# PE's main loop rolled up over two staged eights that GpSimd copies

## The chip, the cores and the metric

The kernel runs on one core of a Trainium2 chip. The metric is the device time of one execution in microseconds (us); the median of the runs shown counts. A core has five engines with a program each: TensorE (PE) multiplies, VectorE (DVE) and ScalarE (ACT) do elementwise work and read PSUM, GpSimd (POOL) does elementwise work in SBUF, SyncE (SP) issues transfers. They meet only at semaphores. Sixteen DMA engines move data between HBM and SBUF; here SP issues the loads of x (queue q1) and ACT the stores (queue q10). All data are float32.

## The reference

For each of the 128 samples `b`, with `x[b]` of 64 channels by 1024 columns:

```python
h = gelu(embedding @ W0 + b0)
h = gelu(h @ W1 + b1)
att = softmax(h @ W2 + b2)                      # 128 x 8
agg_w = einsum('bk,koi->boi', att, weight)      # a 64 x 64 matrix per sample
agg_b = att @ bias_k                            # 64 per sample
out = x + einsum('boi,bih->boh', agg_w, x) + agg_b[:, :, None]
```

x is 33.55 MB and so is the output; all else is small. So nearly all of the traffic is x in and out once, and nearly all of the arithmetic is one 64x64 by 64x1024 product per sample.

## The kernel before

Four samples are a *quad*: 128 partitions hold (sample, half the channels), and two channel rows of 1024 columns lie side by side in each, so a quad is one 1 MB transfer with 8 KB per partition. Two quads are an *eight*, and there are 16 eights (`EIGHTS`). `ring` in SBUF has ten slots (`SLOTS`), each of one eight.

A front part of some 27 us computes the attention, mixes the weights (`mix`, line 291) and writes them as block matrices into `blocks` (lines 171 to 175 on ACT, 244 to 252 on DVE). The block matrices have the identity added, so that the product gives `x + agg_w x` at once.

The main part has a loop over the eights on each engine, written out in full by Python, with no branch on the chip:

- SP (lines 121 to 132) loads eight `n` into slot `n % 10`. From `n = 9` on it first waits until the two stores of eight `n - 9` have landed.
- PE (lines 314 to 333) waits for `x_in` of the slot, and does two halves (`ro`), each of 16 calls of matmul; in the trace a call is two MATMUL and two LDWEIGHTS instructions, so 64 instructions make a half, 128 an eight. Weights come from `blocks`, data from `ring`, results go to the four banks of PSUM of that half. Before a half it waits until DVE and ACT have emptied the same banks of the eight before (`straight_added`, `crossed_added`).
- DVE (lines 255 to 259) adds the bias to the first quad's rows, and ACT (lines 178 to 186) to the second quad's, the latter in two pieces that swap partition halves. Both write into `ring` at `out_slot(n)`, which is `(n - 1) % 10`: not the slot that PE reads but the one before it, whose x PE has done with.
- ACT then issues the two stores of the eight (lines 187 to 192). At the end it waits for the last ten eights' stores.

POOL has only the front part (lines 134 to 147) and is idle afterwards. The order of the work is that of each engine's program; no planner takes part.

Of the kernel before, what the change touches and what calls it, by code (L numbers as in the profile page):

```python
# [5 lines left out]
def cond_resid_kernel(nc, x, cond, w0, b0, w1, b1, w2, b2, weight, bias_k, out):  # L6

    fp32 = mybir.dt.float32
    ALU = mybir.AluOpType
# [3 lines left out]
    B, C, H = x.shape  # L13
    K = weight.shape[0]
    P = 2 * C
    BANK = 512
    NB = 8
    HB = H // BANK
    Q = C // 2
    T = P // Q  # L20
    QUADS = B // T
    EIGHTS = QUADS // 2
    SLOTS = 10
    TR = 4
    TG = P // TR // K
    SETS = 2
# [6 lines left out]
    out_quads = out.rearrange("(g t) (q r) h -> g (t q) (r h)", t=T, r=2)  # L33

    ctx = ExitStack()
    with ctx:  # L36
        def sb(name, shape):
            return ctx.enter_context(nc.sbuf_tensor(name, shape, fp32))

        def sem(name):  # L40
            return ctx.enter_context(nc.semaphore(name))


        ring = sb("ring", [P, SLOTS, 2, 2, H])

        blocks = sb("blocks", [P, QUADS, 2, 2, 2, Q])
        wsets = sb("wsets", [P, SETS, 2 * C])
        wturned = sb("wturned", [P, SETS, 2, 2, Q])
# [13 lines left out]
        sample_eyes = sb("sample_eyes", [P, 2, Q])  # L62
        cond_t = sb("cond_t", [P, B])
        h1_t = sb("h1_t", [P, B])
        h2_t = sb("h2_t", [P, B])
        neg_max = sb("neg_max", [B, 1])
        exps = sb("exps", [B, K])
        exp_sum = sb("exp_sum", [B, 1])
# [28 lines left out]
        sample_eyes_ready = sem("sample_eyes_ready")  # L97
        bias_widened, bias_summed, bias_ready = sem("bias_widened"), sem("bias_summed"), sem("bias_ready")
        same_mixed, cross_mixed = sem("same_mixed"), sem("cross_mixed")
        blocks_same, blocks_cross = sem("blocks_same"), sem("blocks_cross")  # L100
        multiplied = sem("multiplied")
        straight_added, crossed_added = sem("straight_added"), sem("crossed_added")

        block = ctx.enter_context(nc.Block())

# [8 lines left out]
        def out_rows(ro, j):  # L114

            return psum[:, (2 * ro + j) * H:(2 * ro + j + 1) * H]

        def out_slot(n):
            return (n - 1) % SLOTS

        @block.sync
        def _(sp):
            for n in range(EIGHTS):
                if n >= SLOTS - 1:

                    before = n - (SLOTS - 1)
                    sp.wait_ge(stored[before % SLOTS], 32 * (before // SLOTS + 1))
                for j in range(2):
                    sp.dma_start(ring[:, n % SLOTS, j, :, :], x_quads[2 * n + j]).then_inc(x_in[n % SLOTS], 16)
                    if n == 0 and j == 0:  # L130
                        sp.dma_start(w1_sb[:], w1).then_inc(w1_in, 16)
                        sp.dma_start(w2_sb[:], w2).then_inc(w2_in, 16)

        @block.gpsimd
        def _(pool):
            nc.gpsimd.memset(identity[:], 0.0).then_inc(identity_zeroed, 1)  # L136
            pool.wait_ge(identity_zeroed, 1)
            nc.gpsimd.affine_select(out=identity[:], in_=identity[:], compare_op=ALU.not_equal, fill=1.0, base=0,  # L138
                                    pattern=[[-1, P]], channel_multiplier=1).then_inc(identity_ready, 1)
            pool.wait_ge(wsets_in, 16)  # L140
            nc.gpsimd.tensor_copy(wturned[:].rearrange("p s o i q -> p (s o) i q"),
                                  wsets[:].rearrange("p s (o q i) -> p (s o) i q", o=2, i=2)).then_inc(wsets_turned, 1)
            pool.wait_ge(bias_sets_in, 16)
            for r in range(2):
                last = nc.gpsimd.tensor_copy(bias_wide[:, r, :, :], bias_sets[:].rearrange("k (q r) -> k r q", r=2)  # L145
                                             [:, r:r + 1, :].to_broadcast([K, T, Q]))
            last.then_inc(bias_widened, 1)

        @block.scalar
        def _(act):  # L150
            act.dma_start(cond_sb[:], cond).then_inc(cond_in, 16)
            act.dma_start(w0_sb[:], w0).then_inc(w0_in, 16)
            act.dma_start(b0_sb[:], b0.rearrange("(a p) -> a p", a=1)).then_inc(w0_in, 16)
            act.dma_start(b1_sb[:], b1.rearrange("(a p) -> a p", a=1)).then_inc(w1_in, 16)
            act.dma_start(b2_sb[:], b2.rearrange("(a k) -> a k", a=1)).then_inc(w2_in, 16)
            act.dma_start(wsets[:].rearrange("p s m -> p (s m)"),
                          weight.rearrange("k (g o) i a -> g k (o i a)", g=TR * TG)).then_inc(wsets_in, 16)
            act.dma_start(bias_sets[:], bias_k).then_inc(bias_sets_in, 16)

            act.wait_ge(h1_summed, 1)  # L160
            nc.scalar.activation(h1_t[:], h1_ps, ACT.Gelu).then_inc(h1_ready, 1)  # L161
            act.wait_ge(h2_summed, 1)
            nc.scalar.activation(h2_t[:], h2_ps, ACT.Gelu).then_inc(h2_ready, 1)  # L163

            act.wait_ge(max_ready, 1)
            nc.scalar.activation(exps[:], logits_ps, ACT.Exp, bias=neg_max[:],  # L166
                                 accum_out=exp_sum[:]).then_inc(exps_ready, 1)

            act.wait_ge(samples_ready, 1)
            act.wait_ge(cross_mixed, 1)  # L170
            for ro in range(2):
                for u in range(2):
                    last = nc.scalar.activation(block_places(1, ro, u), mixed_weights(1, ro), ACT.Identity,  # L173
                                                scale=sample_mask[:, u:u + 1])
            last.then_inc(blocks_cross, 1)

            act.wait_ge(bias_ready, 1)
            for n in range(EIGHTS):

                for ro in range(2):  # L180
                    act.wait_ge(multiplied, 2 * n + ro + 1)
                    for half in range(2):
                        here, there = slice(half * C, (half + 1) * C), slice((1 - half) * C, (2 - half) * C)
                        last = nc.scalar.activation(ring[there, out_slot(n), 1, ro, :], out_rows(ro, 1)[here, :],  # L184
                                                    ACT.Identity, bias=bias_mixed[here, ro, 1, n:n + 1])
                    last.then_inc(crossed_added, 1)
                act.wait_ge(straight_added, 2 * n + 2)
                act.dma_start(out_quads[2 * n], ring[:, out_slot(n), 0, :, :].rearrange("p r h -> p (r h)")
                              ).then_inc(stored[n % SLOTS], 16)
                act.wait_ge(crossed_added, 2 * n + 2)  # L190
                act.dma_start(out_quads[2 * n + 1], ring[:, out_slot(n), 1, :, :].rearrange("p r h -> p (r h)")  # L191
                              ).then_inc(stored[n % SLOTS], 16)
            for n in range(EIGHTS - SLOTS, EIGHTS):
                act.wait_ge(stored[n % SLOTS], 32 * (n // SLOTS + 1))

        @block.vector
        def _(dve):
# [48 lines left out]
            for ro in range(2):  # L246
                for u in range(2):
# [1 line left out]
                    last = nc.vector.scalar_tensor_tensor(  # L249
                        out=block_places(0, ro, u), in0=mixed_weights(0, ro), scalar=sample_mask[:, u:u + 1], in1=eye,  # L250
                        op0=ALU.mult, op1=ALU.add)
            last.then_inc(blocks_same, 1)

            dve.wait_ge(bias_ready, 1)
            for n in range(EIGHTS):
                for ro in range(2):
                    dve.wait_ge(multiplied, 2 * n + ro + 1)
                    nc.vector.tensor_scalar(ring[:, out_slot(n), 0, ro, :], out_rows(ro, 0),  # L258
                                            bias_mixed[:, ro, 0, n:n + 1], None, ALU.add).then_inc(straight_added, 1)

        @block.tensor
        def _(pe):
# [46 lines left out]
            pe.wait_ge(bias_ready, 1)  # L309
            mix(1, cross_mixed)  # L310

            pe.wait_ge(blocks_same, 1)
            pe.wait_ge(blocks_cross, 1)
            for n in range(EIGHTS):
                pe.wait_ge(x_in[n % SLOTS], 32 * (n // SLOTS + 1))
                for ro in range(2):
                    if n:
                        pe.wait_ge(straight_added, 2 * (n - 1) + ro + 1)
                        pe.wait_ge(crossed_added, 2 * (n - 1) + ro + 1)
                    for step in range(HB):  # L320
                        for ri in range(2):

                            for i in range(2):
                                for j in range(2):
                                    b = step ^ i
                                    half = i ^ j
                                    rows = slice(i * C, (i + 1) * C)
                                    last = nc.tensor.matmul(  # L328
                                        out_rows(ro, j)[half * C:(half + 1) * C, b * BANK:(b + 1) * BANK],
                                        blocks[rows, 2 * n + j, ri, ro, :, :].rearrange("p u q -> p (u q)"),  # L330
                                        ring[rows, n % SLOTS, j, ri, b * BANK:(b + 1) * BANK],
                                        start=ri == 0, stop=ri == 1)
                    last.then_inc(multiplied, 1)


# [22 lines left out]
```

## Time and profile before

| | |
|---|---|
| three runs | 166.94, 167.06 and 167.17 us, median 167.06 |
| profiled execution | 167.12 us, its span 165.3 us |
| PE, ACT, DVE, POOL busy | 126.6, 78.6, 50.4, 1.6 us |
| mean traffic over the span | 409 GB/s |
| bytes moved | 67.62 MB |

The span is the stretch from the first to the last record of the core; what lies around it (1.8 us here) belongs to the execution's time but has no records. Busy time is a sum over the whole span, so an engine's share says nothing of what was late in a given stage: for that one reads the table by stretches, the chain of waits and the DMA rows.

### The profile page before, as it was taken

How to read it: one execution, taken by the hardware profiler on the slowest of the kernel's cores; microseconds unless marked ns; L12 is line 12 of the kernel's file. 1: busy time of each engine (PE TensorE's matmuls, PEld its weight loads, DVE VectorE, ACT ScalarE, POOL GpSimd, SP SyncE). 2: the span in 40 equal slices, each digit the busy share in tenths (PEclk: the TensorE clock that was granted, in tenths of full speed). 3: DMA queues.
4: the chain of work that ended last, by engine and by line, in shares of the span. 5: the costliest groups of instructions: out<-in, count | busy, mean ns of one | idle time of the engine just before them, and what ended most of it. 6: DMA issues, size and time to landing. Idle time of an engine off the chain costs nothing.

```text
span 165.3 us, 2879 instructions
## 1 busy us (share of the span) xinstructions
PE 126.6 (77%) x1298; PEld 51.0 (31%) x1298; DVE 50.4 (30%) x55; ACT 78.6 (48%) x74; POOL 1.6 (1%) x9
## 2 busy tenths in 40 slices
PE   0568434999999999999999999999995999800000
PEld 0347322333333333333333333333331444200000
DVE  2015830034433343333433334333443033410000
ACT  0350054057765577656776567765645555730000
POOL 1001000000000000000000000000000000000000
PEclk9999999999999999999999999999999599995555
DMA  5999999999999999999999999999999999999993
GB/s 175 388 390 416 422 420 414 424 422 416 428 424 428 418 430 424 426 422 430 418 424 426 428 424 424 430 418 432 420 428 422 430 422 426 422 430 426 426 426 135
DMA packets 9969, 67.62 MB, mean 409 GB/s; under 512 B 1252, under 2 KB 1766, under 8 KB 1766
## 3 DMA queue, kind: packets, MB, share of 16 engines
q1 hardware_dynamic: 4896, 33.63, 49.2%
q10 hardware_dynamic: 5062, 33.82, 48.8%
q8 instruction: 10, 0.16, 0.4%
q14 instruction: 1, 0.01, 0.0%
HBM read 33.89 MB, written 33.55 MB: 408 GB/s over the span
## 4 chain that ended last, share of the span: by engine, by line
PE 70%; issue 11%; ACT 4%; ACTq 2%; POOL 1%; POOLq 0%
PE psum L328 65%; ACT ring L184 4%; PE psum L300 3%; ACTq L191 2%; PE psum L287 1%; POOL bias_wide L145 0%; POOLq L36 0%; POOL identity L138 0%; POOL identity L136 0%; POOLq L138 0%; POOLq L347 0%
## 5 line engine op out<-in xcount | busy, mean ns | idle before, releaser
L328 PE MATMUL psum<-ring,blocks 64*64 64x512 f32 x1024 | 114.9, 609 | 6.3 <-issue 4.3
L184 ACT ACTIVATE ring<-psum,bias_mixed 64x1024 f32<-64x1024 f32 x64 | 71.0, 1109 | 48.3 <-PE psum L328 43.7
L328 PEld LDWEIGHTS psum<-ring,blocks 64*64 64x64 f32 x1024 | 42.4, 137 | 78.4 <-issue 78.4
L258 DVE TENSOR_SCALAR ring<-psum,bias_mixed 128x1024 f32<-128x1024 f32 x32 | 41.1, 1284 | 82.0 <-PE psum L328 82.0
L173 ACT ACTIVATE blocks<-psum,sample_mask 128x1024 f32<-128x1024 f32 x4 | 4.1, 1115 | 11.2 <-PE psum L300 11.2
L300 PE MATMUL psum<-att_blocks,wturned 32*32 32x128 f32 x256 | 5.6, 414 | 2.7 <-issue 2.7
L300 PEld LDWEIGHTS psum<-att_blocks,wturned 32*32 32x32 f32 x256 | 4.4, 135 | 3.7 <-issue 3.2
L249 DVE SCALAR_TENSOR_TENSOR blocks<-psum,sample_mask,sample_eyes 128x1024 f32<-128x1024 f32 x4 | 4.9, 1276 | 1.2 <-PE psum L300 1.2
L265 PE MATMUL psum<-identity,cond_sb 128*128 128x128 f32 x1 | 0.5, 476 | 6.2 <-DMA cond_sb<-in_cond_dram 6.2
L161 ACT ACT_TABLE_LOAD x1 | 1.3, 1283 | 4.2 <-issue 4.2
L265 PEld LDWEIGHTS psum<-identity,cond_sb 128*128 128x128 f32 x1 | 0.2, 183 | 6.2 <-DMA cond_sb<-in_cond_dram 6.2
L238 DVE COPY bias_mixed<-psum 32x32 f32<-32x32 f32 x8 | 1.5, 186 | 1.0 <-PE psum L287 0.9
L282 PE MATMUL psum<-identity,att 128*128 128x128 f32 x1 | 0.5, 474 | 1.5 <-DVE att L222 1.5
L287 PE MATMUL psum<-att_t,bias_wide 8*128 8x128 f32 x4 | 1.2, 449 | 0.6 <-POOL bias_wide L145 0.6
L161 ACT ACTIVATE h_t<-psum 128x128 f32<-128x128 f32 x1 | 0.3, 278 | 2.7 <-PE psum L271 2.7
L214 DVE COPY cond_t<-psum 128x128 f32<-128x128 f32 x1 | 0.3, 292 | 4.1 <-PE psum L265 4.1
L166 ACT ACT_TABLE_LOAD x1 | 1.3, 1283 | 0.0
L217 DVE TENSOR_REDUCE neg_max<-psum 128x1 f32<-128x8 f32 x1 | 0.2, 167 | 3.7 <-PE psum L279 3.7
L287 PEld LDWEIGHTS psum<-att_t,bias_wide 8*128 8x128 f32 x4 | 0.9, 319 | 0.8 <-DVE att_t L226 0.8
L163 ACT ACTIVATE h_t<-psum 128x128 f32<-128x128 f32 x1 | 0.3, 277 | 1.2 <-PE psum L275 1.2
L271 PE MATMUL psum<-cond_t,w_sb 128*128 128x128 f32 x2 | 0.8, 502 | 0.0
L275 PE MATMUL psum<-h_t,w_sb 128*128 128x128 f32 x2 | 0.8, 502 | 0.0
(30 smaller groups left out, 10.9 us busy)
## 6 DMA issues: line engine op xcount, KB each, us to landing
ring<-in_x_dram SPq DMA_DIRECT2D x32, 1024.0 KB, 15.3
out_dram<-ring ACTq DMA_DIRECT2D x32, 1024.0 KB, 25.4
wsets<-in_L_cond_weight_dram ACTq DMA_DIRECT2D x1, 128.0 KB, 9.1
cond_sb<-in_cond_dram ACTq DMA_DIRECT2D x1, 64.0 KB, 5.4
w_sb<-in_L_cond_W_dram SPq DMA_DIRECT2D x1, 64.0 KB
w_sb<-in_L_cond_W_dram ACTq DMA_DIRECT2D x1, 64.0 KB
b_sb<-in_L_cond_b_dram ACTq DMA_DIRECT2D x2, 0.5 KB
w_sb<-in_L_cond_W_dram SPq DMA_DIRECT2D x1, 4.0 KB
```

The source lines that it names most:

```text
L161: nc.scalar.activation(h1_t[:], h1_ps, ACT.Gelu).then_inc(h1_ready, 1)
L166: nc.scalar.activation(exps[:], logits_ps, ACT.Exp, bias=neg_max[:], accum_out=exp_sum[:]).then_inc(exps_ready, 1)
L173: last = nc.scalar.activation(block_places(1, ro, u), mixed_weights(1, ro), ACT.Identity, scale=sample_mask[:, u:u + 1])
L184: last = nc.scalar.activation(ring[there, out_slot(n), 1, ro, :], out_rows(ro, 1)[here, :], ACT.Identity, bias=bias_mixed[here, ro, 1, n:n ...
L191: act.dma_start(out_quads[2 * n + 1], ring[:, out_slot(n), 1, :, :].rearrange("p r h -> p (r h)")).then_inc(stored[n % SLOTS], 16)
L238: last = nc.vector.tensor_copy(bias_mixed[rows, :, j, :], bias_ps[rows, :, :].rearrange("p r (n j w) -> p j w r n", j=2, w=T) [:, j, w, :, :])
L249: last = nc.vector.scalar_tensor_tensor(out=block_places(0, ro, u), in0=mixed_weights(0, ro), scalar=sample_mask[:, u:u + 1], in1=eye, op0 ...
L258: nc.vector.tensor_scalar(ring[:, out_slot(n), 0, ro, :], out_rows(ro, 0), bias_mixed[:, ro, 0, n:n + 1], None, ALU.add).then_inc(straight ...
L271: nc.tensor.matmul(h1_ps, w0_sb[:], cond_t[:], start=False, stop=True).then_inc(h1_summed, 1)
L287: last = nc.tensor.matmul(bias_ps[:, r, :], bias_wide[:, r, :, :].rearrange("k t q -> k (t q)"), att_t[:], start=True, stop=True)
L300: last = nc.tensor.matmul(places[w * Q:(w + 1) * Q, :, :], wturned[rows, s, ro, ro ^ crossed, :], att_blocks[rows, w, :, :].rearrange("p g ...
L328: last = nc.tensor.matmul(out_rows(ro, j)[half * C:(half + 1) * C, b * BANK:(b + 1) * BANK], blocks[rows, 2 * n + j, ri, ro, :, :].rearran ...
```

## The change

GpSimd gets a loop over the eights: it copies the x of each eight (two copies of 128x2048) and the eight's block matrices (one copy of 128x512) into one of two fixed buffers, `staged_x` and `staged_blocks` (`PAIR = 2`). Before the copies of eight `n` it waits for `x_in`, and from `n = 2` on for PE to have finished eight `n - 2`. PE reads only the staged buffers. Since their addresses repeat every two eights, PE's loop is now a loop on the chip: eight turns of two eights each, closed by a branch, and its waits compare semaphores with a value computed from the loop's register. DVE and ACT write the output over the x of the same slot, `ring` has eight slots instead of ten, and SP waits for the stores of eight `n - 8`. The semaphores `straight_free` and `crossed_free` take the place of four others: they start at 2 once the block matrices are written. `h2_t` shares the memory of `cond_t`.

```diff
-    SLOTS = 10
+    SLOTS = 8
+    PAIR = 2
...
+        staged_x = sb("staged_x", [P, PAIR, 2, 2, H])
+        staged_blocks = sb("staged_blocks", [P, PAIR, 2, 2, 2, 2, Q])
...
-        h2_t = sb("h2_t", [P, B])
+        h2_t = cond_t
...
-        def out_slot(n):
-            return (n - 1) % SLOTS
...
             for n in range(EIGHTS):
-                if n >= SLOTS - 1:
-                    before = n - (SLOTS - 1)
-                    sp.wait_ge(stored[before % SLOTS], 32 * (before // SLOTS + 1))
+                if n >= SLOTS:
+                    sp.wait_ge(stored[n % SLOTS], 32 * (n // SLOTS))
...
+            for n in range(EIGHTS):
+                pool.wait_ge(x_in[n % SLOTS], 32 * (n // SLOTS + 1))
+                if n >= PAIR:
+                    pool.wait_ge(multiplied, 2 * (n - PAIR) + 2)
+                for j in range(2):
+                    nc.gpsimd.tensor_copy(staged_x[:, n % PAIR, j, :, :], ring[:, n % SLOTS, j, :, :]).then_inc(staged, 1)
+                if n == 0:
+                    pool.wait_ge(straight_free, 1)
+                    pool.wait_ge(crossed_free, 1)
+                nc.gpsimd.tensor_copy(staged_blocks[:, n % PAIR, :, :, :, :, :], blocks[:, 2 * n:2 * n + 2, :, :, :, :]
+                                      ).then_inc(staged, 1)
...
-                        last = nc.scalar.activation(ring[there, out_slot(n), 1, ro, :], out_rows(ro, 1)[here, :],
+                        last = nc.scalar.activation(ring[there, n % SLOTS, 1, ro, :], out_rows(ro, 1)[here, :],
                                                     ACT.Identity, bias=bias_mixed[here, ro, 1, n:n + 1])
-                    last.then_inc(crossed_added, 1)
-                act.wait_ge(straight_added, 2 * n + 2)
-                act.dma_start(out_quads[2 * n], ring[:, out_slot(n), 0, :, :].rearrange("p r h -> p (r h)")
+                    last.then_inc(crossed_free, 1)
+                act.wait_ge(straight_free, 2 * n + 4)
+                act.dma_start(out_quads[2 * n], ring[:, n % SLOTS, 0, :, :].rearrange("p r h -> p (r h)")
                               ).then_inc(stored[n % SLOTS], 16)
...
-            pe.wait_ge(blocks_same, 1)
-            pe.wait_ge(blocks_cross, 1)
-            for n in range(EIGHTS):
-                pe.wait_ge(x_in[n % SLOTS], 32 * (n // SLOTS + 1))
-                for ro in range(2):
-                    if n:
-                        pe.wait_ge(straight_added, 2 * (n - 1) + ro + 1)
-                        pe.wait_ge(crossed_added, 2 * (n - 1) + ro + 1)
...
+            with pe.Fori(0, EIGHTS // PAIR) as m:
+                for a in range(PAIR):
+                    pe.wait_ge(staged, 3 * (PAIR * m + a + 1))
+                    for ro in range(2):
+                        pe.wait_ge(straight_free, 2 * (PAIR * m + a) + ro + 1)
+                        pe.wait_ge(crossed_free, 2 * (PAIR * m + a) + ro + 1).then_inc(banks_taken, 1)
...
+                                            staged_blocks[rows, a, j, ri, ro, :, :].rearrange("p u q -> p (u q)"),
+                                            staged_x[rows, a, j, ri, b * BANK:(b + 1) * BANK],
                                             start=ri == 0, stop=ri == 1)
                         last.then_inc(multiplied, 1)
```

## Rows read from the trace of the kernel before

**Rows 1.** The page: span, busy time of the engines, DMA over 40 slices, DMA queues.

```profile
span 165.3 us, 2879 instructions
PE 126.6 (77%) x1298; PEld 51.0 (31%) x1298; DVE 50.4 (30%) x55; ACT 78.6 (48%) x74; POOL 1.6 (1%) x9
...
DMA  5999999999999999999999999999999999999993
...
q1 hardware_dynamic: 4896, 33.63, 49.2%
q10 hardware_dynamic: 5062, 33.82, 48.8%
q8 instruction: 10, 0.16, 0.4%
```

**Rows 2.** Stretches: us, PE busy, PEld, DVE, ACT, POOL, PEclk, DMA share, GB/s.

```profile
140.00:150.00 10.00, 3.83 (x36) 1.28 (x28) 2.57 (x2) 4.44 (x4) 0.00 (x0) 0.94 1.02 428
150.00:160.00 10.00, 0.00 (x0) 0.00 (x0) 0.00 (x0) 0.00 (x0) 0.00 (x0) 0.50 1.01 426
161.00:162.00 1.00, 0.00 (x0) 0.00 (x0) 0.00 (x0) 0.00 (x0) 0.00 (x0) 0.50 0.78 328
164.00:165.00 1.00, 0.00 (x0) 0.00 (x0) 0.00 (x0) 0.00 (x0) 0.00 (x0) 0.50 0.02 8
```

**Rows 3.** Timeline of ACT, main part: start, length, engine, line, what [idle before].

```profile
37.00 2.23 ACT L184 ACTIVATE ring<-psum,bias_mixed 64x1024 f32<-64x1024 f32 x2 [1.14 <-PE psum L328]
38.31 0.38 ACTq L188 DMA_DIRECT2D out_dram<-ring  x1
...
43.86 2.23 ACT L184 ACTIVATE ring<-psum,bias_mixed 64x1024 f32<-64x1024 f32 x2 [1.20 <-PE psum L328]
45.18 0.34 ACTq L188 DMA_DIRECT2D out_dram<-ring  x1
...
121.66 4.09 ACTq L191 DMA_DIRECT2D out_dram<-ring  x1
...
133.59 2.23 ACT L184 ACTIVATE ring<-psum,bias_mixed 64x1024 f32<-64x1024 f32 x2 [3.31 <-PE psum L328]
137.02 2.23 ACT L184 ACTIVATE ring<-psum,bias_mixed 64x1024 f32<-64x1024 f32 x2 [1.20 <-PE psum L328]
...
143.88 2.23 ACT L184 ACTIVATE ring<-psum,bias_mixed 64x1024 f32<-64x1024 f32 x2 [1.20 <-PE psum L328]
...
146.15 0.57 ACTq L191 DMA_DIRECT2D out_dram<-ring  x1
```

**Rows 4.** Timeline of SP's load of eight 9.

```profile
52.94 0.33 SPq L129 DMA_DIRECT2D ring<-in_x_dram  x1
```

**Rows 5.** POOL's copies by form: busy, mean ns, idle before.

```profile
L145 POOL COPY bias_wide<-bias_sets 8x128 f32<-8x128 f32 x2 | 0.5, 284 | 0.0
L141 POOL COPY wturned<-wsets 128x256 f32<-128x256 f32 x1 | 0.4, 405 | 10.7 <-DMA wsets<-in_L_cond_weight_dram 10.7
```

**Rows 6.** DMA queues from 41.2 to 41.8 us: no packet of q10 yet.

```profile
q1 hardware_dynamic: 36, 0.25, 100.8%
```

**Rows 7.** Code packets from 118.2 to 119.1 us, then from 135.8 to 136.5 us.

```profile
q8 instruction: 1, 0.02, 6.8%
q8 instruction: 1, 0.02, 8.5%
```

**Rows 8.** Stretches of PE alone: us, busy (instructions), PEclk, DMA share, GB/s.

```profile
27.00:33.00 6.00, 6.00 (x32) 1.00 1.01 422
60.00:70.00 10.00, 10.00 (x100) 1.00 1.01 426
128.40:131.80 3.40, 3.40 (x20) 0.50 1.00 424
```

**Rows 9.** DMA issues: count, KB each, median us to landing.

```profile
cond_sb<-in_cond_dram ACTq DMA_DIRECT2D x1, 64.0 KB, 5.4
```

More of the change, by code:

```diff
@@ L99, in cond_resid_kernel @@
         same_mixed, cross_mixed = sem("same_mixed"), sem("cross_mixed")
-        blocks_same, blocks_cross = sem("blocks_same"), sem("blocks_cross")
         multiplied = sem("multiplied")
-        straight_added, crossed_added = sem("straight_added"), sem("crossed_added")
+        staged = sem("staged")
+        banks_taken = sem("banks_taken")
+        straight_free, crossed_free = sem("straight_free"), sem("crossed_free")
         block = ctx.enter_context(nc.Block())
@@ L174, in _ @@
                                                 scale=sample_mask[:, u:u + 1])
-            last.then_inc(blocks_cross, 1)
+            last.then_inc(crossed_free, 2)
             act.wait_ge(bias_ready, 1)
@@ L183, in _ @@
                         here, there = slice(half * C, (half + 1) * C), slice((1 - half) * C, (2 - half) * C)
-                        last = nc.scalar.activation(ring[there, out_slot(n), 1, ro, :], out_rows(ro, 1)[here, :],
+                        last = nc.scalar.activation(ring[there, n % SLOTS, 1, ro, :], out_rows(ro, 1)[here, :],
                                                     ACT.Identity, bias=bias_mixed[here, ro, 1, n:n + 1])
-                    last.then_inc(crossed_added, 1)
-                act.wait_ge(straight_added, 2 * n + 2)
-                act.dma_start(out_quads[2 * n], ring[:, out_slot(n), 0, :, :].rearrange("p r h -> p (r h)")
+                    last.then_inc(crossed_free, 1)
+                act.wait_ge(straight_free, 2 * n + 4)
+                act.dma_start(out_quads[2 * n], ring[:, n % SLOTS, 0, :, :].rearrange("p r h -> p (r h)")
                               ).then_inc(stored[n % SLOTS], 16)
-                act.wait_ge(crossed_added, 2 * n + 2)
-                act.dma_start(out_quads[2 * n + 1], ring[:, out_slot(n), 1, :, :].rearrange("p r h -> p (r h)")
+                act.wait_ge(crossed_free, 2 * n + 4)
+                act.dma_start(out_quads[2 * n + 1], ring[:, n % SLOTS, 1, :, :].rearrange("p r h -> p (r h)")
                               ).then_inc(stored[n % SLOTS], 16)
@@ L251, in _ @@
                         op0=ALU.mult, op1=ALU.add)
-            last.then_inc(blocks_same, 1)
+            last.then_inc(straight_free, 2)
             dve.wait_ge(bias_ready, 1)
@@ L257, in _ @@
                     dve.wait_ge(multiplied, 2 * n + ro + 1)
-                    nc.vector.tensor_scalar(ring[:, out_slot(n), 0, ro, :], out_rows(ro, 0),
-                                            bias_mixed[:, ro, 0, n:n + 1], None, ALU.add).then_inc(straight_added, 1)
+                    nc.vector.tensor_scalar(ring[:, n % SLOTS, 0, ro, :], out_rows(ro, 0),
+                                            bias_mixed[:, ro, 0, n:n + 1], None, ALU.add).then_inc(straight_free, 1)
         @block.tensor
@@ L310, in _ @@
             mix(1, cross_mixed)
-            pe.wait_ge(blocks_same, 1)
-            pe.wait_ge(blocks_cross, 1)
-            for n in range(EIGHTS):
-                pe.wait_ge(x_in[n % SLOTS], 32 * (n // SLOTS + 1))
-                for ro in range(2):
-                    if n:
-                        pe.wait_ge(straight_added, 2 * (n - 1) + ro + 1)
-                        pe.wait_ge(crossed_added, 2 * (n - 1) + ro + 1)
[L320 to L333, printed above, removed]
@@ new lines, in _ @@
+            with pe.Fori(0, EIGHTS // PAIR) as m:
[4 more added lines that the diff above has]
+                        pe.wait_ge(crossed_free, 2 * (PAIR * m + a) + ro + 1).then_inc(banks_taken, 1)
+                        for step in range(HB):
+                            for ri in range(2):
+                                for i in range(2):
+                                    for j in range(2):
+                                        b = step ^ i
+                                        half = i ^ j
+                                        rows = slice(i * C, (i + 1) * C)
+                                        last = nc.tensor.matmul(
+                                            out_rows(ro, j)[half * C:(half + 1) * C, b * BANK:(b + 1) * BANK],
+                                            staged_blocks[rows, a, j, ri, ro, :, :].rearrange("p u q -> p (u q)"),
+                                            staged_x[rows, a, j, ri, b * BANK:(b + 1) * BANK],
+                                            start=ri == 0, stop=ri == 1)
+                        last.then_inc(multiplied, 1)
```

## The prediction

> **What bounds the kernel now.** I read the page's head first. PE is busy for 77% of the span, which invites the thought that PE is the bound, but the line of DMA shares beside it stands at 9 in 38 of its 40 slices, and q1 and q10 together take 98% of the sixteen engines' span [rows 1]. Next the table by stretches: in the last 15 us before the tail the engines do nothing at all, and the DMA goes on at 426 GB/s [rows 2]. Last the timeline of ACT: the last matmuls end at 143.9 us (where ACT's last pair starts), the last store is issued at 146.15, and the data go on until 164.4 or so [rows 2, 3]. So the kernel is bound by its transfers, and a change counts only (a) if it leaves the DMA engines without work somewhere, (b) if it adds or removes transfers, (c) if it makes the last store so late that the backlog of stores is gone before it.
>
> **How much room PE has.** Eight 0 is finished at 37.0 and eight 1 at 43.86, 6.87 us apart [rows 3]; an eight costs the DMA 4.2 MB, 9.8 us at 426 GB/s [rows 2]. From 37.0 to 143.9 lie 106.9 us, of which 15 x 6.87 = 103.1 is work and 3.8 was lost after 121.66, where ACT stuck for 4.09 us in issuing a store and PE waited for its banks and then ran at half pace (PEclk 0.50, 20 matmuls in 3.4 us against 100 in 10 us) [rows 3, 8]. The last store needs 4.9 us of data, and up to 3.5 us from issue to first data (the first store: issued 38.31, no packet of q10 by 41.8 [rows 3, 6]). The engines begin to run dry at 161 [rows 2]. So the last store may be issued as late as 161 - 4.9 - 3.5 = 152.6, and PE, which ends 2.3 us before that issue, may end at 150.3: it has 6.4 us of room, or 10.2 if ACT's 3.8 us don't come back.
>
> **POOL's copies.** The trace has two copies on POOL: 128 elements per partition take 284 ns, 256 take 405 ns [rows 5]. That is 0.95 ns an element and 163 ns fixed. An eight needs two copies of 2048 (2.10 us each) and one of 512 (0.65): 4.85 us. Bounds: without the fixed part 4.4 us; if the whole 284 ns went with the elements (2.2 ns each), 10.2 us. I take 4.9, as the two rows differ only in size. Against PE's 6.87 us an eight, with two buffers, it is hidden: the copies of eight n run while PE does n - 1. The cover ends above 7.5 us an eight (the 10.2 us of room over 14 eights).
> The first row bears on a rule here. POOL's slope in this trace is 0.95 ns an element; the Trainium skill (GPSIMD Engine Reference, section 3.1) puts the best POOL loop at about 1.8 cycles an element, which at its clock of 1.2 GHz would be 1.5 ns. An estimate by that page is 6.9 us of elements and 0.5 fixed, 7.4 us an eight: just at the edge of the cover, and the sum would still not move.
>
> **PE's start.** The x of eight 0 is copied while POOL is idle. What is new on the path is the copy of its block matrices, 0.65 us after ACT has written the last of them, before PE's first matmul. Bounds 0.5 and 1.1 by the same two slopes. PE runs its first 6 us at half pace (32 matmuls in 6 us) [rows 8], so part may come back; I take 0.6, all of it hidden by PE's room but not by the point below.
>
> **Slots, eight for ten.** Ahead of the first store SP now loads 8 eights, not 9: 16.8 MB. Before, eight 9 was issued at 52.94, when q1 had just run out [rows 4]. Now q1 runs out near 45.5 and the stores must fill in. Store 0 (2.1 MB) starts its data at about 42.4, moves 0.6 MB at half rate until 45.5, and the other 1.5 MB alone take 3.5 us, until 49. Store 1 is issued at 45.18 + 0.6 = 45.8 [rows 3] and has data by 49.3 at the latest. The gap is 0.3 us; bounds 0 (its issue was quicker) and 1.5 (PE a further us late). Later the stores have a growing backlog, as PE needs 6.87 us an eight and the DMA 9.8, and there is no gap. Loads from eight 8 on come at stores' pace, 9.8 us apart; the last would land near 131, its copies end at 136, PE at 143 and its store is issued by 146: inside the room.
>
> **The branch and the code.** PE has 1298 matmul and as many weight instructions and some waits, and the kernel has ten code packets of 16 KB [rows 1]: one to some 256 instructions of PE (16 KB / 64 bytes), eight of them in the written-out main part. The body of the loop has 256 matmul and weight instructions and its waits on top, with the register arithmetic for them, so some 280: more than one such block. I can't see in this trace whether code once run stays on the core. If it doesn't, each of the eight turns fetches about two blocks: 16 instead of 8. A block is 16.4 KB at 426/16 GB/s = 0.62 us of one DMA engine, so eight more cost 8 x 0.62 / 16 = 0.3 us of the sum. If it stays, some 6 to 7 fewer: -0.25 us in the mean, up to -1 if the last DMA engine to finish is one that had two of them. I take +0.3.
>
> The same miss would stop PE's sequencer at the seven back edges. How long? No row shows one. From below: the packet itself takes 6.8% x 0.9 us x 16 = 1.0 us [rows 7]. From above: 5.4 us, the landing of a 64 KB load in full traffic [rows 9]; the nearest row is the 3.5 us from a store's issue to its data, so with the packet at most 4.5. I take 4, and 0.4 for the branch and the arithmetic behind it. Against this stands how far the sequencer is ahead of PE. In rows 7 a code packet lies within 0.7 us of 135.82, when ACT freed the banks (133.59 + 2.23 [rows 3]). Counting 548 instructions in front, 64 and a wait per half, and a block boundary each 256, that boundary falls in the last ten instructions of a half whose first matmul runs only at about 137. So the sequencer has issued a whole half before PE starts it: it is some 3.7 us ahead, and of 4.4 us of stall 0.7 is left, 7 x 0.7 = 4.9 us, inside the room of 6.4. PE would end near 37.6 + 103.1 + 4.9 = 145.6.
>
> The trace has no taken branch in PE's stream. The Trainium skill (Runtime: NRT & Kernel Launch, "Instruction fetch mechanics") says that prefetch runs only forward and that a taken branch out of the resident blocks must fetch its target before anything runs. By that rule the miss is certain, not just possible; that and the room decide the second rival.
>
> **Other edits.** Writing over the same slot adds no wait: POOL has copied it before PE multiplied. ACT's last waits are for eight eights rather than ten, on stores that land before the last in any case. `h2_t` in `cond_t` is written after its last reader. All zero.
>
> **Sum.** Profiled 167.12 (span 165.3 and 1.8 around it), 0.06 above the median 167.06. On the median: +0.3 (slots and start) +0.3 (code) = 167.7 us, own range 166.8 to 168.6.
>
> **Rivals.**
> 1. *Faster: the code stays on the core.* Then q8 has 3 or 4 packets, PE never stalls, and the code traffic shrinks: 167.06 - 0.25 to -1, with the gap of 0.3 against it: 166.6. For it: the engine that finishes last is 3 us behind the first [rows 2], so single packets can count. Against: ten packets in strict pace, none kept ahead.
> 2. *Slower: the back edge.* Its place is PE's sequencer at the branch, its price 7 times what exceeds the lead, and it decides from an exposed stall e with 7e > 6.4, about 0.9 us. With 5.4 + 0.4 - 3.7 = 2.1 us, PE ends at 37.6 + 103.1 + 14.7 = 155.4, plus ACT's loss if it returns, 5 to 9 us past the room: 172 to 176. If so long an idle also drops PE's clock as after 121.66, another 1.7 us each: 184 to 188. For it: the rule above; against: the lead.
> 3. *Slower: POOL is the bound.* At 10.2 us an eight: 27.6 + 15 x 10.2 + 6.9 + 2.3 + 3.5 + 4.9 + the tail of 3.4 = 201. Only if the slope of two small copies misleads.
>
> **How the numbers follow.** Transfers remain the bound: 0.57, at 167.7. Rival 1: 0.15. Rival 2: 0.22. Rival 3: 0.06. Below 166.5 I leave 0.05, above 177 some 0.14 (rival 3 and the long stalls of 2), so the range is 166.5 to 177. A measurement can tell 0.2% (0.33 us) from no change: faster than 166.73 is most of rival 1 and little else, 0.15; within 0.2% (to 167.39) the lower part of the first case, 0.27; slower 0.58.
>
> **What would show it.** Right: DMA shares of 9 from slice 2 to 38 as now, q8 near 18 packets, POOL's x copies at 2.1 us, PE's gaps at the seven back edges below 1 us, the last store issued before 152. A hole of the DMA near 49 us confirms the slots' term. Wrong: q8 at 3 or 4 packets (rival 1); a gap of PE of 2 us or more every 14 us with "issue" as its cause, and the DMA share falling below 9 late in the span (rival 2); PE waiting for POOL, with POOL busy over 140 us (rival 3).

## The result, and the profile after

The changed kernel took 169.94 us (median of 4 runs: 167.59, 169.88, 169.99, 170.01) against 167.12 us before (4 runs, 166.94 to 167.23): a ratio of 1.0135, 95% interval [1.0106, 1.0165]. That ratio goes with the means, 169.37 and 167.10 us, and not with the medians (1.017), as one of the four runs took 167.59. The executions of the changed kernel fall into two groups, near 167.4 and near 169.9 us, which e12 takes up; its recorded ratio, 1.0051 [1.0014, 1.0087], leaves out as slow seven of the nine runs of its upper group, though the granted clock is 0.91 to 0.95 in both groups. The prediction was 167.7 us, range 166.5 to 177, slower with a chance of 0.58. The profiled execution took 169.88 us, its span is 168.0 us, 2.7 more than before.

The page of the changed kernel, the lines that answer to [rows 1], with the traffic in GB/s in 40 slices of 4.2 us and two groups of part 5:

```profile
span 168.0 us, 3007 instructions
...
PE 125.2 (75%) x1298; PEld 50.2 (30%) x1298; DVE 54.3 (32%) x55; ACT 78.6 (47%) x74; POOL 70.1 (42%) x57
...
GB/s 164 387 396 425 425 413 427 413 423 421 419 339 378 339 365 429 421 431 425 425 429 427 427 421 429 431 419 433 425 425 425 431 427 419 431 429 419 435 427 92
...
q8 instruction: 3, 0.05, 0.1%
...
L157 POOL COPY staged_x<-ring 128x2048 f32<-128x2048 f32 x32 | 59.7, 1893 | 43.6 <-PE psum L341 33.4
...
L161 POOL COPY staged_blocks<-blocks 128x512 f32<-128x512 f32 x16 | 9.8, 613 | 15.3 <-ACT blocks L188 15.3
```

Four slices in a row, the twelfth to the fifteenth (46 to 63 us), carry 339, 378, 339 and 365 instead of some 425. The missing traffic is (86 + 47 + 86 + 60) x 4.2 / 425 = 2.8 us of all DMA engines: the whole of the difference. Everywhere else the transfers run as before. Two more things stand here: POOL's copies cost 2 x 1.89 + 0.61 = 4.4 us an eight, and there are 3 code packets on q8 where there were 10.

The page's DMA digits all but hide this loss: they are 8, 9, 9 and 9 in the four slices. Single microseconds of the changed kernel show more (us, busy time of PE, PEld, DVE, ACT, POOL, then PEclk, DMA share, GB/s):

```profile
48.00:49.00 1.00, 1.00 (x12) 0.31 (x8) 0.85 (x1) 0.99 (x2) 1.00 (x1) 1.00 0.70 295
49.00:50.00 1.00, 1.00 (x16) 0.41 (x12) 0.00 (x0) 0.80 (x1) 1.00 (x2) 1.00 0.43 180
54.00:55.00 1.00, 1.00 (x12) 0.31 (x8) 0.56 (x1) 0.56 (x1) 0.47 (x1) 1.00 0.97 254
58.00:59.00 1.00, 1.00 (x16) 0.40 (x12) 1.00 (x1) 0.99 (x2) 0.82 (x2) 1.00 0.90 270
```

From 48 to 50 us the DMA engines have no work for part of the time; that is (130 + 245) / 425 = 0.9 us of the loss. The other 1.9 us fall between 53 and 61 us. There the engines count as busy (shares from 0.84 to 1.11) and yet move less, 254 to 319 GB/s in five of the eight microseconds: their packets take longer. Why they do is not shown.

The hole begins where q1 has run out and the stores can't fill in: the second eight's first store is issued at 48.89, when the data of the first eight are nearly through. The timelines of ACT and PE in the changed kernel show how late they are (start, length, engine, line, what [idle before]):

```profile
42.02 0.38 ACTq L203 DMA_DIRECT2D out_dram<-ring  x1
...
48.89 0.34 ACTq L203 DMA_DIRECT2D out_dram<-ring  x1
...
151.10 0.38 ACTq L206 DMA_DIRECT2D out_dram<-ring  x1
...
32.21 104.76 PE L341 MATMUL psum<-staged_x,staged_blocks 64*64 64x512 f32 x960 [5.23 <-POOL staged_blocks L161]
```

The first store is issued at 42.02, not at 38.31 [rows 3], 3.7 us later. PE then does fifteen eights, 960 matmuls, in one piece over seven back edges. The last store, at 151.10, is inside the limit of 152.6 that the prediction worked out, and the traffic before the tail stands at 427 GB/s: the end of the kernel lost nothing. PE stood still for 3.0 us before its last eight, as the x of that eight landed only at some 135 us.

What made the first store late stands in the timeline of the front part of the changed kernel:

```profile
11.67 0.16 DVE L235 RECIPROCAL inv_sum<-exp_sum 128x1 f32<-128x1 f32 x1 [0.77 <-ACT exps L181]
11.87 4.28 DVE L237 TENSOR_SCALAR att<-exps,inv_sum 128x128 f32<-128x128 f32 x1
11.88 0.52 POOL L148 COPY bias_wide<-bias_sets 8x128 f32<-8x128 f32 x2
12.35 3.72 POOL L157 COPY staged_x<-ring 128x2048 f32<-128x2048 f32 x2
16.21 0.18 PEld L297 LDWEIGHTS psum<-identity,att 128*128 128x128 f32 x1 [5.60 <-DVE att L237]
```

VectorE's multiplication that writes `att` (128x128, SBUF to SBUF) takes 4.28 us. It ends at 16.15, 0.08 us after GpSimd's two copies of the first eight's x (12.35 + 3.72 = 16.07). GpSimd had no copies of x to do there before, and nobody needed them until 31 us. PE waits 5.6 us for `att` (1.6 before), and the rest of the front part follows it. `att` ends 4.1 us later than before (16.15 against 12.07), and PE's first main matmul is 5.3 us later (32.21 against 26.95). Some 1.6 us of this delay came back by the first store, since PE's first matmuls ran at half pace for a shorter time.

### The profile page after: what moved, and what is told of

Its sections match the earlier page's. It is cut to its first block, busy times and chain, and to the rows that moved or that the text cites. A ratio compares the mean times of both kernels' runs of the same rounds, so it can differ in the third digit from the quotient of the medians.

```text
span 168.0 us, 3007 instructions
## 1 busy us (share of the span) xinstructions
PE 125.2 (75%) x1298; PEld 50.2 (30%) x1298; DVE 54.3 (32%) x55; ACT 78.6 (47%) x74; POOL 70.1 (42%) x57
## 4 chain that ended last, share of the span: by engine, by line
PE 70%; issue 6%; ACT 5%; DMA 3%; DVE 3%; POOL 2%; POOLq 1%; ACTq 0%
PE psum L341 63%; PE psum L315 3%; DMA cond_sb<-in_cond_dram 3%; DVE att L237 3%; ACT blocks L188 2%; ACT ring L199 1%; POOLq L37 1%; POOL staged_x L157 1%; ACT L181 1%; PE psum L302 1%; POOL staged_blocks L161 1%; PE psum L290 0%; PE psum L284 0%; PE psum L286 0%; PE psum L288 0%
## 5 line engine op out<-in xcount | busy, mean ns | idle before, releaser
L341 PE MATMUL psum<-staged_x,staged_blocks 64*64 64x512 f32 x1024 | 113.6, 603 | 8.2 <-POOL staged_blocks L161 8.2
L157 POOL COPY staged_x<-ring 128x2048 f32<-128x2048 f32 x32 | 59.7, 1893 | 43.6 <-PE psum L341 33.4
L273 DVE TENSOR_SCALAR ring<-psum,bias_mixed 128x1024 f32<-128x1024 f32 x32 | 41.1, 1283 | 83.1 <-PE psum L341 83.1
L341 PEld LDWEIGHTS psum<-staged_x,staged_blocks 64*64 64x64 f32 x1024 | 41.5, 136 | 79.9 <-issue 79.9
L161 POOL COPY staged_blocks<-blocks 128x512 f32<-128x512 f32 x16 | 9.8, 613 | 15.3 <-ACT blocks L188 15.3
L237 DVE TENSOR_SCALAR att<-exps,inv_sum 128x128 f32<-128x128 f32 x1 | 4.3, 4282 | 0.0
L176 ACT ACT_TABLE_LOAD x1 | 1.3, 1283 | 4.1 <-issue 4.1
```

What stands on the lines that cost most here:

```text
L157: nc.gpsimd.tensor_copy(staged_x[:, n % PAIR, j, :, :], ring[:, n % SLOTS, j, :, :]).then_inc(staged, 1)
L161: nc.gpsimd.tensor_copy(staged_blocks[:, n % PAIR, :, :, :, :, :], blocks[:, 2 * n:2 * n + 2, :, :, :, :]).then_inc(staged, 1)
L237: nc.vector.tensor_scalar(att[:], exps[:].unsqueeze(1).to_broadcast([B, TR * TG, K]), inv_sum[:], None, ALU.mult).then_inc(att_ready, 1)
L273: nc.vector.tensor_scalar(ring[:, n % SLOTS, 0, ro, :], out_rows(ro, 0), bias_mixed[:, ro, 0, n:n + 1], None, ALU.add).then_inc(straight_f ...
L341: last = nc.tensor.matmul(out_rows(ro, j)[half * C:(half + 1) * C, b * BANK:(b + 1) * BANK], staged_blocks[rows, a, j, ri, ro, :, :].rearr ...
```

## The experiments

The theory: (1) GpSimd's early copies hold VectorE's `att`, which makes the first store 3.7 us later; (2) that costs only because eight slots leave SP no ninth eight to load meanwhile. Rivals: the staging or the slots cost it by themselves, or the rolled loop does. Ratios are to the kernel before on the same chip, with 95% intervals.

**e1: the copies wait for att.**

```diff
+            pool.wait_ge(att_ready, 1)
             for n in range(EIGHTS):
                 pool.wait_ge(x_in[n % SLOTS], 32 * (n // SLOTS + 1))
```

> The changed kernel, but GpSimd's loop of copies begins only when VectorE's att is written. Theory 1 (VectorE's att, a 128x128 multiplication from SBUF to SBUF, was held for the 3.7 us of GpSimd's first two copies, and the 2.8 us come from the first store being 3.7 us later): att takes 0.3 us again instead of 4.28, ACT's first store is issued at 38.5 to 39.2 us instead of 42.0, the DMA line has no slice under 400 GB/s, and the time is 167.1 to 167.7 us. Rival (the staging itself costs the time, through the second buffer, GpSimd's stage and eight slots): still 169.5 to 170.

Measured: 167.29 us (12 runs), ratio 1.0018 [1.0006, 1.0029]. Rows of e1's timelines, and its line of traffic:

```profile
11.90 0.29 DVE L238 TENSOR_SCALAR att<-exps,inv_sum 128x128 f32<-128x128 f32 x1
12.29 3.72 POOL L158 COPY staged_x<-ring 128x2048 f32<-128x2048 f32 x2
...
38.31 0.38 ACTq L204 DMA_DIRECT2D out_dram<-ring  x1
...
GB/s 171 385 393 416 422 420 416 426 420 416 426 426 426 410 426 428 426 424 432 424 426 426 426 428 424 426 428 424 428 426 428 426 422 430 426 428 426 430 426 91
```

`att` takes 0.29 us, the copies lie behind it, and the first store is issued at 38.31, to the hundredth where it was before the change. The second and third slices are at 385 and 393, as before the change (388 and 390), and from there to the tail none is below 410. So one wait on GpSimd gives back all but 0.3 us. The staging, the eight slots and the rolled loop cost next to nothing together.

**e3: att on ScalarE, the copies left early.**

```diff
-            nc.vector.tensor_scalar(att[:], exps[:].unsqueeze(1).to_broadcast([B, TR * TG, K]), inv_sum[:], None,
-                                    ALU.mult).then_inc(att_ready, 1)
+            act.wait_ge(inv_ready, 1)
+            nc.scalar.activation(att[:], exps[:].unsqueeze(1).to_broadcast([B, TR * TG, K]), ACT.Identity,
+                                 scale=inv_sum[:]).then_inc(att_ready, 1)
```

> The changed kernel with its early copies on GpSimd left where they are, but the 128x128 multiplication that writes att runs on ScalarE instead of VectorE. Theory 1, as contention between VectorE and GpSimd alone: ScalarE's att takes about 0.3 us though GpSimd copies at the same time, the first store is issued near 38.5 to 39.3 us, the time is 167.1 to 167.7 us. Rival (GpSimd's copies slow whoever uses SBUF): ScalarE's att takes about 4 us as well and the time stays at 169.5 to 170.

Measured: 167.61 us (6 runs), ratio 1.0044 [1.0031, 1.0058]. e3's timeline:

```profile
11.76 3.72 POOL L157 COPY staged_x<-ring 128x2048 f32<-128x2048 f32 x2
11.96 0.40 ACT L185 ACTIVATE att<-exps,inv_sum 128x128 f32<-128x128 f32 x1 [0.23 <-DVE inv_sum L239]
```

ScalarE writes the same 128x128 in 0.40 us in the middle of GpSimd's copies. It is not SBUF that is busy, then, but something that VectorE and GpSimd share. The Trainium skill (SBUF — State Buffer, "Who interferes with whom") has it as an exclusive lock on one pair of ports, held for a whole instruction, and names `tensor_scalar` among VectorE's instructions that can need it. The rows agree on who waits, with 4.28 us of VectorE beside GpSimd's copies and 0.40 of ScalarE, but the wait went on over two GpSimd instructions and not one; that the shared thing is a port is the Trainium skill's word, and no run here isolates it. That e3 is 0.3 us above e1 is not explained; its first store is issued at 38.34.

**e2: PE's loop written out, on e1.** `with pe.Fori(0, EIGHTS // PAIR) as m:` becomes `for m in range(EIGHTS // PAIR):`.

> As e1_copies_after_att, but PE's main loop is written out again, with constants in its waits: the staging stays, the branch and the register waits go. Code packets go back from 3 to 10 or 11. Theory 2 (the rolled loop takes 7 code packets of 0.6 us off one DMA engine each, 0.27 us in the mean): 0.2 to 0.6 us slower than e1. Rival (the code's packets are hidden): the same as e1 within 0.15 us.

Measured: 167.36 us (12 runs), ratio 1.0022 [1.0010, 1.0033], with ten code packets again. The expected 0.2 to 0.6 us did not appear: rolling PE's loop changes nothing that can be measured, neither by its branch nor by seven packets fewer.

**e5: only the two copies, in the kernel before.** Ten slots, no staging, no rolled loop. The copies go into the memory of the block matrices, so ACT and DVE also wait for them (`spared`) before they write those; by then they are long over.

```diff
+            pool.wait_ge(x_in[0], 32)
+            for j in range(2):
+                last = nc.gpsimd.tensor_copy(blocks[:, 8 * j:8 * j + 8, :, :, :, :],
+                                             ring[:, 0, j, :, :]...)
+            last.then_inc(spared, 1)
```

> The kernel before, ten slots, no staging and no rolled loop, with only two GpSimd copies of 128x2048 added after bias_wide (out of slot 0 into the block matrices' memory, which is written over later). Theory 1: VectorE's att takes 3.5 to 4.3 us, the first store is issued near 42 us; with ten slots the DMA has one more eight to load meanwhile, so it costs less than the 2.8 us: 167.3 to 169 us. Rival: att stays at 0.3 us and the time at 167.1.

Measured: 167.22 us (12 runs), ratio 1.0014 [1.0005, 1.0024]: just under the range expected. Rows of e5's timelines:

```profile
11.76 3.72 POOL L151 COPY blocks<-ring 128x2048 f32<-128x2048 f32 x2
11.94 3.62 DVE L230 TENSOR_SCALAR att<-exps,inv_sum 128x128 f32<-128x128 f32 x1
...
42.01 0.38 ACTq L196 DMA_DIRECT2D out_dram<-ring  x1
```

`att` is held in a kernel that has nothing else of the change, again until 0.08 us after the copies' end (15.48 and 15.56), and the first store is as late as in the changed kernel. Yet it costs 0.2 us, not 2.8. The hold alone costs next to nothing, as ten slots cover it.

**e4 and e6: the kernel before with nine slots, without and with the copies of e5.** With its scheme of writing one slot back, nine slots let SP load eight eights ahead, as many as in the changed kernel. `SLOTS = 9` is all of e4; e6 adds the lines of e5.

> The kernel before with nine slots instead of ten, so that 8 eights are loaded ahead of the first store's landing, as in the changed kernel; nothing else. The slots' term of the prediction was 0.3 us (bounds 0 and 1.5): 167.2 to 167.6 us, with no slice of the DMA line under 400 GB/s. Rival (eight eights ahead are too few in any case): 169 us or more.

> The kernel before with nine slots and the two GpSimd copies of e5 in the front part: both of the changed kernel's conditions without staging and without a rolled loop. Theory 1 with its condition (the late first store costs only where no ninth eight is left to load): 169.3 to 170.2 us, with slices of 340 to 380 GB/s between 46 and 63 us. Rival (the two terms add up: 0.1 us of e5 and what e4 costs): 167.2 to 167.8 us.

Measured: e4 167.11 us (12 runs), ratio 1.0001 [0.9987, 1.0015]; e6 168.56 us (12 runs, from 166.95 to 169.36), ratio 1.0067 [1.0038, 1.0095]. e6's line of traffic:

```profile
GB/s 171 397 407 425 419 423 419 423 419 421 417 413 360 346 399 423 431 423 425 429 421 427 427 419 431 425 425 427 423 427 423 429 425 421 432 423 431 427 427 157
```

The loss of the ninth eight ahead costs nothing as long as the first store is on time (e4, 0.1 us under its expected range), and the hold costs next to nothing with ten slots (e5). Together they open a hole at 50 to 63 us (360, 346, 399). The terms don't add up (0.1 and 0.0 would), they need each other. The size fell short of what I expected: in e6's profile `att` was held for 4.06 us, but the first store came at 40.85, not 42.0. The front part is not the reason: from `att`'s end to PE's first main matmul it takes 15.1 us in e6 and 15.2 in e5. From that matmul to the first store it is 9.8 us against 11.3, as e5's matmuls ran at half pace for longer; from 31 to 35 us e5 has 20 of them and e6 has 25 (stretches of PE alone, e5's first, then e6's: us, busy, PEclk, DMA share, GB/s):

```profile
31.00:35.00 4.00, 4.00 (x20) 1.00 1.02 426
...
31.00:35.00 4.00, 3.96 (x25) 1.00 1.01 422
```

This time from first matmul to first store runs from 9.8 to 11.4 us over the traces of all runs, the kernel before included, so each first store carries up to 1.5 us that the edits did not set. It may be part of why e6's executions spread so widely; what sets the length of the slow stretch is open.

**e11: a late first store with another cause.** On e1, ScalarE does four spare evictions of 128x1024 into the unused second buffer ahead of the crossed block matrices.

```diff
             act.wait_ge(cross_mixed, 1)
+            for spare in range(4):
+                nc.scalar.activation(staged_x[:, 1, spare // 2, spare % 2, :].rearrange("p (a q) -> p a q", a=QUADS),
+                                     mixed_weights(1, 1), ACT.Identity, scale=sample_mask[:, 1:2])
```

> As e1_copies_after_att (VectorE's att is not held), with four spare ScalarE evictions of 128x1024 ahead of those that write the crossed block matrices, into a staging buffer that is not yet in use: the main part and the first store start 4.1 us later for a reason that has nothing to do with GpSimd. Theory 1 (what costs is the lateness of the first store with eight slots): att 0.3 us, first store near 42.4 us, 169.3 to 170.4 us. Rival (the held port costs in some other way, a late first store is hidden): 167.1 to 167.7 us as e1.

Measured: 170.37 us (6 runs), ratio 1.0213 [1.0177, 1.0249]. e11's line of traffic, `att` and the first store:

```profile
GB/s 158 393 407 419 419 417 423 417 425 421 380 302 308 411 419 429 421 425 421 432 429 421 427 434 423 425 431 429 421 425 434 427 419 431 431 421 425 436 427 97
...
L241 DVE TENSOR_SCALAR att<-exps,inv_sum 128x128 f32<-128x128 f32 x1 | 0.3, 288 | 0.0
...
43.17 0.38 ACTq L207 DMA_DIRECT2D out_dram<-ring  x1
```

`att` is untouched (288 ns), the first store comes at 43.17 (some 42.4 was expected), and the hole is there (380, 302, 308, 411). The six runs lie between 169.98 and 171.81 us, and the interval has 2% inside it. The lateness is the cause, whatever makes it. Side by side, the executions that were profiled with eight eights ahead:

| first store issued | time of that execution |
|---|---|
| 38.0 to 38.6 us (e1, e2, e3, e4, e8, e9, e10) | 167.1 to 167.6 us |
| 40.85 us (e6) | 168.57 us |
| 42.02 us (the changed kernel) | 169.88 us |
| 42.54 us (e12) | 169.62 us |
| 43.17 us (e11) | 170.07 us |

**e12: the changed kernel again.**

> The changed kernel once more, for more executions on the chip that runs e11. Of its four runs three took 169.9 to 170.0 us and one 167.59. Theory 1 with a race (in some executions GpSimd's copies start later than VectorE's att, and nothing is held): two groups again, near 170 and near 167.5 us, and nothing in between. Rival (a spread that has another cause): values in between as often.

Measured, 12 runs: 167.11, 167.38, 167.39, and nine from 169.14 to 170.39, median 169.64. The kernel before took 167.11 us beside it. With the first series that is 12 of 16 near 169.9 and 4 near 167.4, and nothing between 167.6 and 169.1. Both profiles fell into the upper group, with `att` at 4.28 and 4.06 us. That `att` escapes the hold in the lower group fits its times, which are those of e1, but no trace shows it. The traces do show how close the race is. GpSimd's big copies can start only after its two small ones (`bias_wide`), and these wait for loads; in the trace of the kernel before they lie behind `att`:

```profile
11.78 0.29 DVE L222 TENSOR_SCALAR att<-exps,inv_sum 128x128 f32<-128x128 f32 x1
12.14 0.41 POOL L141 COPY wturned<-wsets 128x256 f32<-128x256 f32 x1 [10.67 <-DMA wsets<-in_L_cond_weight_dram]
12.48 0.52 POOL L145 COPY bias_wide<-bias_sets 8x128 f32<-8x128 f32 x2
```

There GpSimd is free at 13.00, 0.9 us after `att` has ended, and in e9 it is 0.6 us; in the other eleven traces it is free between 11.3 and 12.4 us, before or within 0.3 us of the end of an unheld `att`.

**e9 and e10: what the back edge costs when nothing covers it.** On e1, PE waits at the end of each turn for its own last matmul (`pe.wait_ge(multiplied, 4 * m + 4)`), so its sequencer branches with no lead; e10 is the same with the loop written out.

> As e1_copies_after_att, but PE waits at the end of each turn until its own last matmul has finished, so that its sequencer has no lead when it branches; its pair is e10, the same wait with the loop written out. Theory 3 (the turn's code stays on the core, so the branch costs 0.1 to 0.3 us): PE's idle time at a back edge is 0.2 to 0.6 us longer than in e10, and there are 3 code packets. Rival (each back edge waits for code): 1 to 4.5 us longer and 16 packets or more.

> As e9, with PE's loop written out. PE's idle time at the end of each pair of eights is then that of the drained wait alone, 0.1 to 0.4 us; 10 code packets. Both theories expect 167.1 to 168 us here; e9 is within 0.3 us of it by theory 3 and 2 us or more above it by the rival.

Measured: e9 167.50 us (10 runs), 1.0021 [1.0009, 1.0034]; e10 167.34 us (10 runs), 1.0010 [0.9997, 1.0022]. First stores of eights two apart by ACT's timeline, of e9:

```profile
59.64 0.34 ACTq L204 DMA_DIRECT2D out_dram<-ring  x1
...
74.35 0.34 ACTq L204 DMA_DIRECT2D out_dram<-ring  x1
```

and of e10:

```profile
59.49 0.34 ACTq L204 DMA_DIRECT2D out_dram<-ring  x1
...
73.58 0.34 ACTq L204 DMA_DIRECT2D out_dram<-ring  x1
```

A turn takes 14.71 us rolled and 14.09 written out, against 2 x 6.87 = 13.74 without the wait. The whole price of a back edge, branch and register arithmetic and refilling, is 0.62 us with no lead. In the changed kernel it is hidden. That is just over what was expected for e9 (0.2 to 0.6), and the rival's 1 to 4.5 us did not occur.

**e8: a long turn.** On e1, eight eights to a turn: two turns of over 1040 instructions instead of eight of some 260.

> As e1_copies_after_att, but one turn of PE's loop holds eight eights, over 1040 instructions instead of some 260 and two turns instead of eight. If a turn of that length still stays on the core: the second turn brings no code packets, so 6 or 7 in all, and 167.1 to 167.7 us. Rival (only a short body stays): 10 packets as in the kernel before, PE stands still at the one back edge, still hidden: the same time.

Measured: 167.33 us (10 runs), 1.0015 [1.0000, 1.0030]. The page of e8, and its timeline of PE:

```profile
q8 instruction: 6, 0.10, 0.2%
...
27.82 98.59 PE L343 MATMUL psum<-staged_x,staged_blocks 64*64 64x512 f32 x896 [5.22 <-POOL staged_blocks L162]
```

Six packets in all, and fourteen eights in one piece across the one back edge (the turn ends after 512 matmuls, near 84 us). All six came before 80 us, so the second turn brought no code: PE keeps at least the 1040 instructions of a turn, some four blocks of 256.

## Why the prediction was right or wrong

The frame was right: transfers bound the kernel before and after, and the time follows the holes in them. The likeliest case, 167.7 us with 166.8 to 168.6 around it, missed by 2.2 us, because one step failed. That the result is slower and inside the range of 166.5 to 177 is luck: no case of the prediction was priced between 168.6 and 172, the range reached so high only for stalls at the back edge, which did not occur, and half of the 0.6 us of the sum was code traffic, which did not occur either. Without the hold that nobody foresaw, e1 measured 0.2 to 0.3 us over the kernel before, which the prediction would have counted as no change.

- **What bounds it: right. PE's room: enough, but less than said.** The last store at 151.10 was inside 152.6, and the traffic stayed full to the tail. But the step on the slots had the last x near 131 us, PE's end at 143 and the last store by 146. The copies of the last eight began at 135.47, PE ended at 148.8, and the last store came 5 us late. In e1, with its first store on time, it came at 148.99, so most of this is not the hold's doing: the last loads came later than at the 9.8 us apart that the step assumed.
- **POOL's copies: right in size, wrong in what they touch.** 4.85 us an eight predicted, 4.4 measured (1.89 for 2.10, 0.61 for 0.65), and hidden behind PE as said; the 7.4 us of the estimate beside it did not occur. (The two rows behind the slope differ in partitions too, 8 against 128, and not only in size; it came out at 0.83 ns for 0.95.) But the step priced them only against PE and did not ask who else runs beside them. "The x of eight 0 is copied while POOL is idle" was true, and it was there that VectorE stood in line. The trace of before could have raised the question, though not settled it: GpSimd comes free 0.9 us behind `att` there, by its rows at e12. The page of the Trainium skill named at e3 has the rule, and I did not weigh it.
- **PE's start: the failed term.** 0.6 us predicted (bounds 0.5 and 1.1), 3.7 measured at the first store. The term counted the copy of the block matrices and put the copies of x at nothing, because POOL was idle; what it left out is the 4.0 us by which they held `att`. The copy of the block matrices itself took 0.61, and at half pace most of it came back, as in e1, where the first store is at 38.31.
- **Slots: the right mechanism with a wrong input.** The step put the hole near 49 us and 0.3 us in size, with 1.5 us if PE came one us later. The first hole is at 48 to 50 us, but with 3.7 us of delay it grew to 0.9 us and was followed by 1.9 us more, of slower packets, a loss that the step did not have. With the first store on time (38.0 to 38.6) e1, e2, e8, e9 and e10 measured 0.2 to 0.4 us over before, e3 0.5 and e4 0.0; e8's trace has a hole of the size predicted, 0.3 us, but from 54 to 56 us (385 and 328 GB/s).
- **The branch and the code: wrong, without effect.** I took 16 packets in the loop and +0.3 us. There were three in all, the last of them between 42 and 44 us, in the first turn. So the miss that the prediction called certain by the rule it cites came at none of the seven back edges: the code of a turn stays on the core (also in e8), and the first rival's mechanism happened. But its gain did not: fewer packets by seven made no difference (e1 against e2).
- **The back edge: right that it is hidden, wrong why.** I had 4.4 us of stall against 3.7 of lead. e9 against e10 put it at 0.62 us with no lead at all.
- **The rivals.** The second and third did not occur. None had the hold of `att`, or a first store that is late from any cause beyond the 1.5 us of the slots' bounds.

Settled: the 2.8 us are a first store 3.7 us late (e1, e11), from VectorE's `att` held behind GpSimd's copies (e1, e3, e5), and it costs more than 0.2 us only with eight eights ahead (e4, e5, e6). Open: what decides in which of its two groups an execution of the changed kernel falls, what sets the length of PE's slow stretch at its start, why the packets between 53 and 61 us took longer, and why e3 lies above e1. No variant was faster than the kernel before.

## What to carry to other kernels

An engine that is idle is not free to use: before giving it work, list what runs beside the new instructions on every engine that may share a port with it, above all in a serial front part where one held instruction delays all that follows. In a kernel bound by transfers, ask of each delay whether the transfers have other work until it is over: the same 3.7 us cost 0.2 us with ten slots and 2.8 with eight. Look for the loss in the traffic in GB/s and not in the busy share, which stood at 0.9 or more in three of the four slices that lost time. Two changes that are each free, fewer buffers and a later start, can be dear together, so test them as a pair.

## What the runs showed of the hardware

- VectorE's `tensor_scalar` of 128x128, SBUF to SBUF in float32, waited for both of two back-to-back GpSimd copies, not for one: it ended 0.08 us after the second in the changed kernel, e5, e6 and e12. By its record it had begun 0.5 us before the copies did in the changed kernel, where alone it would have been over (0.29 us); the records don't tell when the hold began. GpSimd's two copies of 8x128 ran beside `att` in e1 (11.76 to 12.34) and did not hold it (0.29 us).
- VectorE's evictions out of PSUM were not slowed by GpSimd's copies: 1283 ns each for 32 of them in the changed kernel, 1284 before. Nor was its multiplication that writes `att_blocks` out of PSUM and an SBUF mask: 0.67 us beside the copies in e1, 0.67 in the kernel before without them.
- Code of over 1040 instructions on TensorE stays for a second turn, with no packet. A back edge of PE's loop costs 0.62 us in full where nothing is queued ahead (e9 against e10), and nothing that can be measured where PE's queue is filled (e1 against e2).
- GpSimd copies a float32 element per partition in 0.83 ns: (1893 - 613) ns over 1536 elements.
